# A two-layer graph network: normalised rows kept in SBUF, and the edge sort's tables made ahead of its counting products

## What was changed

Front, sort: the two chain products of the group totals come ahead of the counting products, and each of the six parts gets its spread product right behind its counting products. VectorE's parity tables come ahead of its wait for the edges.

Front, mixing: the rows normalised for the table are kept in x1 (with a column of ones) and used again by attend, which no longer normalises. c0 has the identity added, so that the product gives the residual too; its bias row is made 128 rows high and added on VectorE, in place of a matmul. The row statistics are taken inside attend. The bias of the second MLP product is an add on VectorE. Four sort groups run between the products of the fold. TensorE's first two loops are written out.

Layer 1: the transposed rows are kept from K to U, c1 has the identity added, and U adds the bias to x in place on GpSimd. K waits for its first weights alone. Stage F multiplies by the inverse sums and adds the bias in one VectorE operation per tile and head, and the time bias moves from F to K on GpSimd.

```diff
@@ group_products
+    pe.wait_ge(k["s_groups_summed"], 1)
+    pe.matmul(small[1][0:GN, 0:T], k["chain"][:, :], k["tot"][:, :], start=True, stop=True)
+    pe.matmul(small[1][0:GN, T:2 * T], ones[0:GN, 0:GN], k["tot"][:, :], start=True, stop=True).then_inc(k["s_chained"], 1)
     for q in range(XP):
         for i in range(GC):
             pe.matmul(bank[1 + q][:, 0:(g1 - g0) * T], k["before_bf"][:, :],
...
-    pe.wait_ge(k["s_groups_summed"], 1)
-    pe.matmul(small[1][0:GN, 0:T], k["chain"][:, :], k["tot"][:, :], start=True, stop=True)
-    pe.matmul(small[1][0:GN, T:2 * T], ones[0:GN, 0:GN], k["tot"][:, :], start=True, stop=True).then_inc(k["s_prefix"], 1)
-    for q in range(XP):
-        g0, g1 = q * XG, min(q * XG + XG, GN)
         pe.wait_ge(k["s_spread"], q + 1)
         pe.matmul(bank[1 + q][:, 0:(g1 - g0) * T], k["ones_bf"][0:GN, :], k["spread"][:, g0:g1, :], start=False, stop=True
@@ front
-    BODY_AT, ATTEND_AT, MLP_AT = 12, 38, 64
+    BODY_AT, FOLD_AT, ATTEND_AT, MLP_AT = 12, 38, 42, 68
@@ front, vector
-            def attend_in(t, b):
-                wait_count(v, s_b_tr, t - 1)
-                wait_count(v, s_b_x1, t - 1)
-                v.tensor_scalar(xn[:, b, 0:D], tile_of(g["x"], t), tile_of(g["mv"], t)[:, 0:1],
-                                g["rstd"][:, bass.ds(t, 1)], ALU.subtract, ALU.mult).then_inc(s_b_xn, 1)
+            def row_stats(t):
+                v.wait_ge(s_b_x1, t + 1)
+                v.bn_stats(tile_of(stats, t), tile_of(x1, t)[:, 0:D]).then_inc(s_b_st, 1)
 
             def attend(t, b):
-                if not at_last(t):
-                    attend_in(t + 1, 1 - b)
                 sort_step(t + ATTEND_AT + 2, b)
+                if inside(t - 1, T):
+                    row_stats(t - 1)
                 v.wait_ge(s_b_mm, t + 1)
-                v.wait_ge(s_b_xn, t + 1)
-                v.tensor_tensor(tile_of(x1, t), ps_h[b][0:P, 0:D], xn[:, b, 0:D], ALU.add).then_inc(s_b_x1, 1)
+                v.tensor_tensor(tile_of(x1, t)[:, 0:D], ps_h[b][0:P, 0:D], c0b[0:P, :], ALU.add).then_inc(s_b_x1, 1)
...
-            layer_stats(v, x1, stats, mv1, rstd1, s_b_st, s_m_var)
+            close_stats(v, stats, mv1, rstd1, s_b_st, T, s_m_var)
@@ front, vector, mlp_out
+                v.wait_ge(s_m_sum, t + 1)
+                v.tensor_tensor(tile_of(g["x"], t), tile_of(g["x"], t), fb2[:, :], ALU.add).then_inc(s_m_out, 1)
@@ front, tensor
-            over_tiles(pe, body)
+            for t in range(T):
+                body(t, t % 2)
...
                 for c in range(KC):
-                    pe.matmul(ps_h[b][0:P, 0:D], xT[:, b, c, :], c0[:, c, :], start=c == 0, stop=False)
-                pe.matmul(ps_h[b][0:P, 0:D], g["ones"][0:1, 0:P], c0_row[:, :], start=False, stop=True).then_inc(s_b_mm, 1)
+                    mm = pe.matmul(ps_h[b][0:P, 0:D], xT[:, b, c, :], c0[:, c, :], start=c == 0, stop=c == 1)
+                mm.then_inc(s_b_mm, 1)
...
-                pe.matmul(ps_h[b][0:P, 0:D], g["ones"][0:1, 0:P], fb2[:, :], start=False, stop=True).then_inc(s_m_y, 1)
@@ gat_finish, vector
-                v.tensor_tensor(heads(t), heads(t), den[:, t, :].unsqueeze(3).broadcast_to([P, CH, NH, HD]),
-                                ALU.mult).then_inc(s_o, 1)
+                for t in range(c * CH, (c + 1) * CH):
+                    for h in range(NH):
+                        cols = slice(h * HD, (h + 1) * HD)
+                        o = v.scalar_tensor_tensor(out=agg[:, t, cols], in0=agg[:, t, cols], scalar=den[:, t, h:h + 1],
+                                                   in1=bias[:, :], op0=ALU.mult, op1=ALU.add)
+                o.then_inc(s_o, 1)
@@ l1_keys_values
-            v.wait_ge(s_w, 48)
+            v.wait_ge(s_w, 16)
+            centre(0)
@@ l1_update, tensor, turn
-                for c in range(KC):
-                    pe.transpose(bank[b][:, c * 128:c * 128 + P], xn[:, b, c * 128:(c + 1) * 128], g["ident"][0:P, 0:P])
-                pe.transpose(bank[b][0:HD, 256:256 + P], tm[:, b, :], g["ident"][0:P, 0:P]).then_inc(s_tr, 1)
+                pe.wait_ge(s_tm, t + 1)
+                pe.transpose(bank[b][0:HD, 256:256 + P], tm[:, b, :], g["ident"][0:P, 0:P]).then_inc(s_tr, 1)
@@ l1_update, vector
-                v.tensor_tensor(tile_of(x, t), tile_of(x, t), xb[:, b, :], ALU.add).then_inc(s_x0, 1)
```

More of the change, by code:

```diff
@@ L186, in sort_buffers @@
         rows=st.sb("sorted", [128, 2, GB * PAY]))
-    for name in ("hot_made", "group_tot", "prefix", "places", "groups_summed", "spread", "found", "dest", "dest_turned", "dest_ready",
+    for name in ("hot_made", "group_tot", "chained", "places", "groups_summed", "spread", "found", "dest", "dest_turned", "dest_ready",
                  "odd", "prepared", "sorted", "evicted", "whole", "table", "place"):
@@ L465, in front @@
         stats = st.sb("stats", [P, T, 6])
-        xn = st.sb("xn", [P, 2, D + 1])
+        xn = st.sb("xn", [P, 2, D])
         xT = st.sb("xT", [128, 2, KC, P])
+        bqw = st.sb("bq_wide", [128, KC, 128])
         tab = st.sb("tab", [P, 2, TAB + NH])
@@ L483, in front @@
         c0 = part_of(KC, D)
[L484 to L486 removed]
+        c0b = part_of(1, D)[:, 0, :]
+        x1 = work[0:P, :].rearrange("p (t f) -> p t f", f=D + 1)
         mv1 = st.sb("mv1", [P, T, 2])
@@ L507, in front @@
         s_gram, s_fold_pe, s_fold = st.sem("gram"), st.sem("fold_pe"), st.sem("fold")
-        s_b_xn, s_b_tr, s_b_xT, s_b_mm, s_b_x1, s_b_st = (st.sem("b_" + n) for n in (
-            "xn", "tr", "xT", "mm", "x1", "stat"))
+        s_b_tr, s_b_xT, s_b_mm, s_b_x1, s_b_st, s_c0b, s_m_sum = (st.sem("b_" + n) for n in (
+            "tr", "xT", "mm", "x1", "stat", "c0_rows", "sum"))
         s_m_xn, s_m_tr, s_m_xT, s_m_h, s_m_g, s_m_y, s_m_out, s_m_var, s_m_rstd = (st.sem("m_" + n) for n in (
@@ L559, in _ @@
             gp.memset(pay[:, EM, 0:AT], 0.0).then_inc(s_none, 1)
-            gp.iota(g["bin_no"][:, :], [[1, T + 1]], base=0, channel_multiplier=0,
+            gp.memset(g["ones"][:, :], 1.0).then_inc(s_ones, 1)
+            gp.iota(k["odd_row"][:, :].rearrange("p (n b) -> p n b", b=2), [[0, GN // 2], [1, 2]], base=0, channel_multiplier=0,
                     allow_small_or_imprecise_dtypes=True).then_inc(s_const, 1)
-            gp.iota(g["tile_at"][:, :], [[SLOT, ET]], base=0, channel_multiplier=0,
-                    allow_small_or_imprecise_dtypes=True).then_inc(s_const, 1)
-            gp.memset(g["ones"][:, :], 1.0).then_inc(s_ones, 1)
             gp.wait_ge(s_ones, 1)
@@ L600, in _ @@
             v.memset(dst_i[:, EM:EC], 0).then_inc(s_none, 1)
-            v.wait_ge(s_edges, 64)
-            v.tensor_copy(src_f[:, :], src_i[:, :]).then_inc(s_own, 1)
-            v.wait_ge(s_own, 1)
-            v.tensor_scalar(own[:, :], src_f[:, :], 0.5, 1.0 / P, ALU.add, ALU.mult).then_inc(s_own, 1)
-            v.wait_ge(s_own, 2)
-            v.tensor_scalar(own[:, :], own[:, :], -0.5, HALF, ALU.add, ALU.add).then_inc(s_own, 1)
-            v.wait_ge(s_own, 3)
-            v.tensor_scalar(own[:, :], own[:, :], -HALF, None, ALU.add).then_inc(s_own, 1)
-            v.wait_ge(s_own, 4)
-            v.wait_ge(s_const, 13)
-            for w in range(0, T, GB):
-                v.tensor_tensor(k["onehot"][:, w:w + GB, :], own[:, :].unsqueeze(1).broadcast_to([EP, GB, EC]),
-                                g["bin_no"][:, w:w + GB].unsqueeze(2).broadcast_to([EP, GB, EC]), ALU.is_equal
-                                ).then_inc(k["s_hot_made"], 1)
+            v.wait_ge(s_const, 3)
             v.tensor_tensor(k["odd_sel"][:, :], k["odd_row"][0:GN, :], g["ident"][0:GN, 0:GN], ALU.mult).then_inc(k["s_odd"], 1)
@@ L629, in _ @@
             v.tensor_scalar(k["sign"][:, 4:5], k["odd"][:, :], 2.0 * DUMP, float(SLOT * ET), ALU.mult, ALU.add).then_inc(k["s_odd"], 1)
+            v.wait_ge(s_edges, 64)
+            v.tensor_copy(src_f[:, :], src_i[:, :]).then_inc(s_own, 1)
+            v.wait_ge(s_own, 1)
+            v.tensor_scalar(own[:, :], src_f[:, :], 0.5, 1.0 / P, ALU.add, ALU.mult).then_inc(s_own, 1)
+            v.wait_ge(s_own, 2)
+            v.tensor_scalar(own[:, :], own[:, :], -0.5, HALF, ALU.add, ALU.add).then_inc(s_own, 1)
+            v.wait_ge(s_own, 3)
+            v.tensor_scalar(own[:, :], own[:, :], -HALF, None, ALU.add).then_inc(s_own, 1)
+            v.wait_ge(s_own, 4)
+            v.wait_ge(s_const, 12)
+            for w in range(0, T, GB):
+                v.tensor_tensor(k["onehot"][:, w:w + GB, :], own[:, :].unsqueeze(1).broadcast_to([EP, GB, EC]),
+                                g["bin_no"][:, w:w + GB].unsqueeze(2).broadcast_to([EP, GB, EC]), ALU.is_equal
+                                ).then_inc(k["s_hot_made"], 1)
             by_group = own[:, :].rearrange("p (g i) -> p g i", i=GC)
@@ L702, in _ @@
             sort_step(BODY_AT + T + 2, 1)
+            sort_step(FOLD_AT + 2, 0)
+            v.tensor_copy(bqw[:, :, :], bq[:, :].unsqueeze(2).broadcast_to([128, KC, 128])).then_inc(s_c0b, 1)
```

(119 more changed lines are left out.)

86 lines of the change are left out of this document (49 added, 37 removed).

## What the kernel has to compute

```python
def mix0(x):                            # x: the normalised rows
    q, k, v = split(x @ w_qkv + b_qkv)  # 4 heads of 64
    attn = softmax(einsum('bhnd,bhne->bhde', k * scale, v))
    x = x + einsum('bhde,bhne->bhnd', attn, q)
    h = layernorm(x, norm_g, norm_b)
    h = gelu(h @ w_fc1 + b_fc1) @ w_fc2 + b_fc2
    return x + h
xn = layernorm(x)
x = x + gat(xn, src, dst) + mix0(xn)    # gat: exp weights over edges, summed by src, elu(out + b)
x = x + experts0(layernorm(x))
xn = layernorm(x)
x = x + edge_mlp(xn, src, edge_attr) + mix1(xn)  # mix1: normed k, v; q (k'v) w_out / N + b_out
x = x + experts1(layernorm(x))
```

## Baseline

| | us |
|---|---|
| median of 3 runs (2452.82 to 2459.19) | 2458.22 |
| profiled execution | 2458.47 |
| its span | 2456.8 |
| TensorE matmul busy | 2072.0 (84%) |
| VectorE busy | 1410.0 (57%) |
| ScalarE busy | 612.4 (25%) |
| GpSimd busy | 967.8 (39%) |

### Profiler output for the unedited kernel

The page is one execution under the profiler, slowest core; times in us unless marked ns, Lnnn a source line. Parts: engine busy times, 40 slices in busy tenths (PEclk is TensorE's granted clock), DMA queues, the critical chain, the costliest instruction groups (busy, mean ns, idle before and its releaser), DMA issues. The chain is left out here.

```text
span 2456.8 us, 41814 instructions
## 1 busy us (share of the span) xinstructions
PE 2072.0 (84%) x12304; PEld 1725.5 (70%) x12305; DVE 1410.0 (57%) x2977; ACT 612.4 (25%) x2012; POOL 967.8 (39%) x842
## 2 busy tenths in 40 slices
PE   5497778997988888887149999995898949999997
PEld 3395557885666666665149999995455749999997
DVE  7964344442888888887853333332774464555553
ACT  0032113332222222222213333331343311111111
POOL 0231111222777777775423444442001134444443
PEclk9597778998999999999559999998998759999999
DMA  7910000002332323233261222222700422222221
GB/s 212 140 40 17 16 16 15 20 22 55 53 59 51 58 50 58 51 59 24 67 200 32 32 38 33 38 34 59 229 0 0 127 78 34 34 33 33 33 34 17
DMA packets 210383, 135.15 MB, mean 55 GB/s; under 512 B 140729, under 2 KB 189974, under 8 KB 210199
## 3 DMA queue, kind: packets, MB, share of 16 engines
q1 hardware_dynamic: 160192, 81.55, 13.2%
q0 software_dynamic: 40576, 52.03, 12.7%
q10 hardware_dynamic: 9558, 0.90, 0.3%
HBM read 91.19 MB, written 45.09 MB: 55 GB/s over the span
## 5 line engine op out<-in xcount | busy, mean ns | idle before, releaser
L1042 POOL DMA_INDIRECT D_hg<-table,D_pay x440 | 418.6, 951 | 138.7 <-issue 121.3
L1138 PE MATMUL bank<-D_val,D_hot 128*125 128x325 f32 x880 | 282.6, 444 | 6.1 <-DVE D_val L1082 3.0
L592 POOL DMA_INDIRECT slots<-A_sorted,A_dest_i x104 | 102.9, 989 | 445.2 <-DVE A_sorted L319 419.2
L1824 PEld LDWEIGHTS bank<-E_xT,E_w 128*128 128x128 f32 x2240 | 261.6, 194 | 2.8
L1824 PE MATMUL bank<-E_xT,E_w 128*128 128x128 f32 x2240 | 261.8, 277 | 0.0
L1092 DVE TENSOR_TENSOR G_agg<-G_agg,bank 125x325 f32 x440 | 215.3, 489 | 39.4 <-DVE G_agg L1092 23.3
L1645 POOL DMA_INDIRECT out_dram<-E_y,M_place x56 | 133.2, 2378 | 225.1 <-DVE E_y L1871 118.3
L1704 PEld LDWEIGHTS bank<-E_xT,E_w 128*128 128x128 f32 x1792 | 210.7, 193 | 2.8
L1704 PE MATMUL bank<-E_xT,E_w 128*128 128x128 f32 x1792 | 210.9, 276 | 0.0
L1645 POOL DMA_INDIRECT sums<-E_y,M_place x56 | 119.1, 2127 | 223.6 <-DVE E_y L1743 113.2
L1717 PE MATMUL bank<-M_w_out,E_hT 128*128 x896 | 202.8, 379 | 1.2 <-DVE E_y L1743 1.2
(11 more groups left out here) (397 smaller groups left out, 3465.3 us busy)
## 6 DMA issues: line engine op xcount, KB each, us to landing
W_w_in<-in_L_ffn_w_T SPq DMA_DIRECT2D x32, 341.0 KB
W_w_in<-in_L_ffn_W_T SPq DMA_DIRECT2D x16, 512.0 KB
M_w_out<-in_L_ffn_W_T SPq DMA_DIRECT2D x8, 1024.0 KB
slots<-A_work SPq DMA_DIRECT2D x8, 935.0 KB, 10.1
D_pay<-slots SPq DMA_DIRECT2D x110, 68.0 KB, 2.1
D_hg<-table,D_pay POOLq DMA_INDIRECT x440, 2.5
A_pay<-in_edge_attr SPq DMA_DIRECT2D x16, 400.0 KB, 5.7
xn_rows<-R_xn SPq DMA_DIRECT2D x10, 560.0 KB
```

The lines of the kernel that those rows point to most:

```text
L1042: gp.indirect_dma_start(hg[:, b, j, :], None, g["table"], bass.IndirectOffsetOnAxis(ap=pay[:, b, j, AT + 1:PAY].bitcast(I32), axis=0)).the ...
L1138: pe.matmul(bank[4 + j][0:P, 0:VW], hot[:, b % VR, j, :], val[:, b % VR, j, :], start=True, stop=True).then_inc(s_main, 1)
L1824: pe.matmul(out, w13[:, b, c, part, m * 128:(m + 1) * 128], xT[:, b, c, :], start=c == 0, stop=c == 1)
```

## Expected

The front was taken as bounded by TensorE, in attend by a chain around it. Front 84, keys and update stages 8 and 12, finish of the attention 0: 104 us less, 2354 us, range 2325 to 2390.

## Measured

Run time went down by 5.9%.

The kernel takes 2312.21 us (median of 4 runs, 2310.06 to 2313.41) against 2457.97 us before: ratio 0.941, 95% interval 0.9393 to 0.9426. It is 145.8 us faster, 41.8 us more than forecast and 12.8 us under the low end of the range.

What follows compares the result with a forecast made beforehand.

Steps and rivals of the forecast that it cites:

- Stage F: Finish of the attention: GpSimd's bias add goes, 100 small VectorE operations cost +6 us, given back by VectorE working alone: 0.
- the tighter attend loop may also raise the granted clock; I add nothing for it: Attend loop: a possible rise of TensorE's granted clock, counted at nothing in the forecast.
- The front as a whole: Front, 0 to 589 us: terms of 32, 22, 17, 8, 9 and 4 make 92 us, taken as 84.
- The attend loop's bias products: Attend loop: bias products cost TensorE 21.6 us and go, counted as 22 us less.
- The overlap of the front's terms: Front: the terms, 92 us in sum, overlap a little, so 84 us were taken.
- The early chain products: Front, sort: they free VectorE of up to 9.9 us of waiting for TensorE, counted as 9 us.
- The statistics inside attend: Front: 25 row statistics move from behind the attend loop into it, where VectorE has room, 8 us less.
- The MLP's bias products: MLP: bias products of 17.3 us leave TensorE for an add on VectorE off the path, 17 us less.
- The sort groups in the fold: Front: four groups move from the MLP into gaps of the fold, worth 6.5 us of TensorE, counted as 4 us.
- Layer 1's shorter wait for weights: Keys stage: waits for the first load, half the bytes, instead of 19.9 us for three; counted as 8 us less.
- The update stage: Layer 1's update: loses 9.5 us of transposes on its bounding engine and 3.7 us of their waits; estimated 12 us less.
- The strongest way to the other side: Written-out loops and small operations cost issue time, the sort's ring paces attend, gain eaten: 2475 us; slower by over 0.3%: 0.02.

## Review

### Why the prediction was right in its direction and too small

**The main cause of the outcome** is the loop that applies c0 ("attend"): 82.9 of the 145.8 us. It was slow for two reasons that hang together. Each tile waited in a chain, in which VectorE prepared a sort group, added, and normalised rows again before TensorE could transpose them, and TensorE stood about 1.4 us. And in a loop with such waits the granted clock of TensorE was 0.73, going back and forth between 1.2 and 2.4 GHz. The change keeps the normalised rows, so that TensorE no longer waits for them, and takes the bias products off TensorE; the clock in the loop is 1.00. With the chain alone put back into the changed kernel it took 2376.5 us instead of 2312.2, at a clock of 0.80 in the loop. With chain and bias products both put back it took 2398.1 us.

**The step that failed: "the tighter attend loop may also raise the granted clock; I add nothing for it".** That term was about 30 us. Tiles of the old loop took 4.45 us at full clock and 7.2 us at half, 5.8 on average (144.5 us for 25); tiles of the new one take 2.24 us. At full clock the loop would have gained 25 x (4.45 - 2.24) = 55 us, and 54 had been forecast (32 for the wait and 22 for the bias products). The other 28 us are the clock. The kernel before, with three useless products added in each tile's wait, took 2425.2 us against 2455.1: 29.9 us from the clock alone, with the chain as it was. The trace before held the warning: the product with c0 took 544 ns on average where the same shape takes 379 ns at full clock.

The front as a whole gave 125.5 us where 84 had been forecast, and that is the miss: some 29 us in attend, 8 us taken off for an overlap, and about 5 us in the other stretches of the front. The stages behind it gave 20 us, as forecast, but from other places.

The Trainium skill, "TensorE: Matmul & The Clock Gate", section "What's actually happening", says that a gate passes a share of the array's clock pulses according to how busy the array has been, and names two states, 1.2 and 2.4 GHz. The traces agree on the two states: the same pair of products with c0 takes 1.03 us in one tile and 1.91 us a few tiles later. A stretch's mean busy share did not order the clocks here: TensorE was busy 77% of the old loop at 0.73, and 66% of the stretch with chain and fillers at 0.99.

**The attend loop's bias products: too much alone.** Counted at 21.6 us, their time in the old trace, part of it at the low clock. Put back alone into the changed kernel they cost 12 us (14.6 in the loop's trace). I had also counted them, and the product with c0, into the chain. But at full clock both ended before VectorE came to the add that needs them, and with the chain and a full clock a tile took 4.8 us with and without the bias product; once the chain was gone, they counted.

**The overlap of the front's terms.** I took 8 us off a sum of 92. Nothing overlapped: apart from attend the front's stretches gave 42.6 us, against 38 forecast before that cut.

**The early chain products: right by the traces.** I counted 9 us of VectorE's wait for them. The table loop is reached 9.6 us sooner; up to it VectorE's busy time is unchanged (106.4 and 106.5 us) and its idle time fell from about 19 to 10 us. No run put them back alone.

**The statistics inside attend: right.** The gap between attend's last add and the MLP shrank by 8.8 us, 8 forecast.

**The MLP's bias products: right in kind.** The MLP became 21.7 us shorter, for 17.3 us of products and the four sort groups that left it. With the groups back in it, it took 2.1 us longer, so some 19.6 us are left for the products. No run put those back alone.

**The sort groups in the fold: too much, and partly by luck.** Counted at 4 us for filling gaps of the fold; with them back in the MLP the kernel took 2312.8 us instead of 2312.2, and the front ended 1.5 us later. They made attend start 3.0 us later and the MLP 2.1 us shorter; what they gained came from attend, which began at the low clock without them and took 2.5 us longer.

**Layer 1's shorter wait for weights: wrong.** I counted 8 us of a wait of 19.9, since the stage would wait for half the bytes. But 19.9 us was VectorE's whole idle time: only the last 8.3 us lay behind the issue of the first load. That part fell to 5.3 us, the whole to 16.6, and the stage became 1.2 us shorter.

**The update stage: too much.** It gave 7.8 us where 12 were counted, for 9.5 us of transposes and most of 3.7 us of waits. The transposes went, and TensorE's busy time fell by 7.8 us (70.8 to 63.1). The wait is still there: TensorE stood 3.3 us at the start of the stage before and 3.2 us after.

**Stage F: right that the terms nearly balance, wrong in the sizes.** This stage finishes the graph attention. The hundred small operations cost 5.1 us more than the five they replace, near the 6 counted. I let VectorE working alone give just that back, so that the stage would stay the same; but the ten large operations behind them fell from 25.3 to 14.9 us, and the stage by 5.0. The change leaves their code alone and takes GpSimd's 28 us of elementwise work out of the stage. The Trainium skill, "GPSIMD Engine Reference", section "1. Specifications", says that the two engines share SBUF interfaces and contend when VectorE's instruction has two inputs in SBUF, as these have; the traces agree. In the kernel before, the four of the ten that ran beside GpSimd's work took 3.88 to 4.48 us, and the six behind it 1.47 to 1.49 us, as all ten do after the change. No run put GpSimd's work back alone, so this reading rests on the two traces.

**The stage of the edge sums** became 3.7 us shorter with its code unchanged but for one more small load. It is not explained.

**The strongest way to the other side did not come.** The written-out loops and the sort's ring were to eat the gain. The ring kept pace at 2.24 us a tile, with waits of 3.0 us for it in the whole loop. With the written-out loop kept and chain and bias products put back all of attend's gain was lost, so the loop's form decides nothing here. The 2475 us didn't follow from their terms either: 100 us on top of 2354 give 2454.

### What to carry to other kernels

Where a loop's TensorE stands a microsecond or two per turn, price its products at full clock as well as by their mean; the difference is time that can come back with the wait, on top of the wait. Here the three groups of products had about 35 us more of busy time than at full clock (49.4, 40.1 and 21.6 against 33.3, 25.7 and 17.3 us), and 30 us came back, on a forecast of 54. Look first for a recomputation in the chain (a normalisation whose result already existed). If the wait can't be removed, work put into it can pay even if its result is thrown away. Not every product did: one with a single row left the clock low. And before you count an idle time as the wait for a load, look when the load was issued.

### What was not expected of the hardware

- Waits of 1.4 us in tiles of 4.5 us went with a mean granted clock of 0.73; 0.94 us of filler per tile raised it to 0.98, though TensorE still waited 14.2 us in the loop. With the other chain, 37.3 us of waits in a loop of 116 us went with a clock of 0.99 once the filler was there, and 46.6 us in 131 with 0.80 without it. So with the filler the clock stayed full beside waits of 1.65 us per tile.
- The kind of product mattered. In the loop with the chain, three products of 128 rows per tile (0.83 us) took the clock from 0.80 to 0.99. One product of a single row (0.69 us) in nearly the same place did not: with it the clock was 0.71. In a loop without waits the single-row product left the clock at 1.00. What in the product makes the difference was not tried.
- The price of the single-row product depended on what stood around it: 14.6 us for 25 where TensorE never waited, nothing per tile in the chain at full clock (4.8 us with and without it), about 1 us per tile in the chain at the low clock.
- VectorE's operation of 1280 elements with two SBUF inputs took 3.9 to 4.5 us while GpSimd worked and 1.5 us when it did not, in one and the same stage.
- VectorE could start 8.3 us after the issue of the first of three weight loads (1, 0.5 and 0.5 MB) when it waited for all three, and 5.3 us after it when it waited for the first alone.
